# Gated cross-attention and sparse FFN on one core: w2 loaded once, and 203 unread matmuls among TensorE's first instructions

## The chip, the cores and the metric

The kernel runs on one core of one Trainium2 chip. Its engines are TensorE (PE, with its weight loads shown as PEld), VectorE (DVE), ScalarE (ACT), GpSimd (POOL) and the queue of SyncE (SP), which issues all the DMAs of this kernel. Each engine works through its own instructions strictly in the order written and waits on semaphores. The metric is the device time of one execution in microseconds (us); lower is better. TensorE's granted clock is given as a share of full speed: 1.00 is 2.4 GHz and 0.50 is 1.2 GHz.

## What is computed

Two residual steps on x of 32 x 64 x 512 (`_gelu`, `_silu` and the like of the reference's file are not used):

```python
q = einsum('oc,bcn->bon', Wq, Q) + bq      # Q = layernorm(x), 32 x 64 weights
k = einsum('oc,bcn->bon', Wk, K) + bk      # K = V = ctx
v = einsum('oc,bcn->bon', Wv, V) + bv
energy = einsum('bcn,bcm->bnm', q, k)      # 512 x 512 for each batch entry
out = gamma * einsum('bcm,bnm->bcn', v, softmax(energy)) + V
x = x + tanh(g_xattn) * out
xf = layernorm(x).reshape(2048, 512)
inter = xf @ c1_w.T @ c2_w.T               # rank 16, 1792 columns
idx = argmax(inter in 56 blocks of 32)     # one row picked in each block
h = relu(sum(w1[idx] * xf))
x = x + tanh(g_ffn) * (h @ w2t[idx])
```

The kernel does not gather: it computes all 1792 columns of `h`, masks those that were not picked, and multiplies by all of `w2t`.

## The kernel before

**Tiling.** A *pair* is two batch entries, 128 rows; there are 16 pairs, p = 0 to 15. A *tile* of the FFN is two pairs, 256 rows; there are 8 tiles, t = 0 to 7. In pairs and tiles most products are split into a high and a low half of lower precision, so each product is three matmuls (high by high, low by high, high by low).

**A pair's way.** `xn`, `xn_high` (ACT) and `xn_low` (POOL) prepare x, `ctx_high` (ACT) and `ctx_low` (POOL) the context. `proj_q`, `proj_k` and `proj_v` are PE's projections; `q_high`, `k_high` (ACT) and `q_low`, `k_low` (DVE) take q and k out of PSUM, `v_scale`, `v_high`, `v_low` take v. Four times a pair, i = 0 to 3: `energy` (PE, 2 matmuls), `energy_max` (DVE), `energy_exp` (ACT, two halves), `p_high` (ACT), `p_low` (DVE), and two DMA transposes, `turn_high` and `turn_low` (SP). `weigh_high` and `weigh_low` (PE, 16 and 8 matmuls) need all eight transposes. The reciprocal of the sums goes out to DRAM and back as rows (`recip_out`, `recip_in`). `normed` (DVE, the line of `att`) closes the attention; `residual` (POOL, res<-att,res), `res_stats`, `res_sum` (DVE), `res_power` (POOL), `y`, `y_high` (ACT) and `y_low` (POOL) make the second layer norm, and `turn_x2` transposes it.

**The FFN.** `rank` (PE, 12 matmuls) with `rank_high`, `rank_low` (the lines of `ts`) gives the rank-16 product; four times a pair, c = 0 to 3, `mask` (PE, 1 matmul) and `pick` (DVE, a maximum into `bmax` and a comparison into `eq`) find the chosen rows; `turn_mask` transposes them into `eqt`. A tile's `up` (PE, 14 blocks of 13 matmuls of 256 columns) needs `x2` and `eqt` of both of its pairs and, in tile 0, each block of w1 transposed; `relu` and `h_low` take the result, and `down` (PE, 84 matmuls of 512 columns) multiplies by w2. `up` and `down` use the two PSUM banks psF0 and psF1 in turn.

**Weights.** w1 and w2 come in 14 blocks of 128 x 512 in fp32 through a ring of six slots, `stage` (`SLOTS = 6`). For each w1 block ACT sums absolute values (`w1_sum`), DVE makes a scale (`w1_scale`), ACT and DVE or POOL split it (`w1_high`, `w1_low`), and SP transposes it (`turn_w1`). w2 is read twice: its 14 blocks go through the ring once for their largest value (`w2_sum`, then `w2_largest` on DVE, `w2_all` on POOL, which is an all-reduce over partitions, and `w2_scale` on DVE), and a second time to be split (`w2_high` on ACT; `w2_low` on DVE for even, on POOL for odd blocks). That makes 42 loads of 256 KB, `load_weights` 0 to 41. The first `down` waits for all 14 `w2_low`.

**What sets the order.** Each engine walks one list, `plan()`, sorted by a number written by hand beside every step (PAIR_FIRST, PAIR_SECOND, PAIR_ITEMS, PAIR_LAST, the TILE tables and WEIGHT_ITEMS, each shifted by a start from PAIR_AT or TILE_AT), and emits the steps that are its own. So the tables alone decide what stands behind what on an engine. In both orders the attention of pairs 0, 1 and 2 stands in PE's list ahead of the first `up`, and so do the `rank` and `mask` of pairs 0 and 1.

Of the kernel before, what the change touches and what calls it, by code (L numbers as in the profile page):

```python
# [44 lines left out]
PAIR_FIRST = [(-351.82, "power"), (-346.43, "ctx_high"), (-345.73, "stats"), (-338.18, "xn"),  # L45
              (-289.49, "stats_sum"), (-288.36, "ctx_low"), (-281.55, "proj_k"), (-237.64, "xn_high"),
              (-223.18, "z_ctx"), (-221.75, "xn_low"), (-194.81, "proj_q"), (-152.03, "q_high"),
              (-149.07, "k_high"), (-146.89, "q_low"), (-139.39, "k_low"), (-138.84, "proj_v"),
              (-119.13, "v_scale"), (-115.75, "z_add"), (-113.87, "energy", 0), (-100.75, "v_high"),
              (-96.96, "energy_max", 0), (-96.33, "v_low"), (-89.06, "energy_exp", 0), (-86.61, "energy", 1),  # L50
              (-85.02, "p_high", 0), (-77.56, "energy_max", 1), (-68.77, "energy", 2), (-66.08, "turn_v"),
              (-63.55, "p_low", 0), (-60.56, "energy_exp", 1), (-54.09, "turn_high", 0), (-50.91, "energy_max", 2),
              (-49.57, "p_high", 1), (-39.07, "turn_low", 0), (-38.16, "p_low", 1), (-26.5, "energy_exp", 2),
              (-22.55, "load"), (-14.76, "turn_low", 1), (-9.7, "energy", 3), (-7.95, "p_high", 2),
              (-6.31, "energy_max", 3), (-5.63, "energy_exp", 3), (-2.37, "turn_high", 1), (4.43, "recip"),
              (6.19, "p_high", 3), (8.24, "p_low", 2), (9.31, "turn_high", 2), (18.81, "recip_out"),
              (25.45, "turn_high", 3), (31.35, "weigh_high"), (32.41, "turn_low", 2), (34.56, "p_low", 3),
              (39.49, "recip_in"), (41.37, "turn_low", 3), (47.57, "weigh_low"), (63.64, "normed"),
              (72.46, "residual"), (73.28, "res_stats"), (73.33, "res_power"), (77.99, "y"), (78.07, "res_sum"),
              (78.11, "y_high"), (83.38, "y_low"), (87.37, "turn_x2"), (98.17, "rank"), (110.41, "rank_high"),  # L60
              (111.35, "rank_low"), (113.76, "mask", 0), (118.67, "pick", 0), (124.85, "mask", 1),
              (142.08, "pick", 1), (144.2, "mask", 2), (159.46, "pick", 2), (163.3, "mask", 3),
              (164.18, "pick", 3), (171.54, "turn_mask")]

PAIR_SECOND = [(-162.29, "stats"), (-162.12, "z_ctx"), (-159.21, "stats_sum"), (-150, "power"), (-92.22, "xn"),
               (-92.17, "ctx_high"), (-87.86, "xn_high"), (-86.9, "xn_low"), (-78.44, "proj_q"),
               (-72.58, "ctx_low"), (-70.57, "q_high"), (-69.92, "proj_k"), (-65.81, "z_add"), (-60.91, "q_low"),
               (-55.08, "proj_v"), (-47.4, "k_high"), (-43.45, "load"), (-38.42, "v_scale"), (-37.32, "k_low"),
               (-37.23, "v_high"), (-34.6, "energy", 0), (-33.49, "energy_max", 0), (-31.05, "energy_exp", 0),
               (-30.5, "v_low"), (-27.49, "p_high", 0), (-24.59, "energy", 1), (-24.37, "p_low", 0),  # L70
               (-24.07, "energy_max", 1), (-18.92, "turn_low", 0), (-17.73, "energy", 2),
               (-17.03, "energy_exp", 1), (-14.57, "energy_max", 2), (-11.91, "turn_high", 0),
               (-7.21, "energy_exp", 2), (-6.69, "p_high", 1), (-6.25, "energy", 3), (6.31, "turn_high", 1),
               (6.69, "p_high", 2), (6.8, "p_low", 1), (22.55, "energy_max", 3), (22.92, "turn_high", 2),
               (24.73, "energy_exp", 3), (25.52, "recip"), (33.83, "p_low", 2), (41.06, "turn_low", 1),
               (43.62, "recip_out"), (43.77, "turn_v"), (44.34, "p_high", 3), (45.07, "p_low", 3),
               (47.64, "turn_high", 3), (49.61, "turn_low", 2), (55.72, "turn_low", 3), (59.47, "weigh_high"),
               (60.84, "recip_in"), (63.81, "weigh_low"), (70.11, "normed"), (73.77, "residual"),
               (74.72, "res_stats"), (76.16, "res_sum"), (78.69, "res_power"), (79.11, "y_high"), (83.52, "y"),
               (85.8, "y_low"), (85.97, "turn_x2"), (90.85, "rank"), (91.1, "rank_high"), (94.3, "rank_low"),  # L80
               (95.05, "mask", 0), (97.21, "pick", 0), (97.6, "mask", 1), (98.02, "pick", 1), (98.17, "mask", 2),
               (102.6, "pick", 2), (107.7, "mask", 3), (108.62, "pick", 3), (111.48, "turn_mask")]

PAIR_ITEMS = [(-126.22, "load"), (-73.13, "ctx_high"), (-61.21, "ctx_low"), (-59.72, "stats"),
              (-57.5, "stats_sum"), (-51.74, "power"), (-35.35, "xn"), (-34.2, "xn_high"), (-31.12, "proj_k"),
              (-26.66, "k_high"), (-24.97, "z_ctx"), (-24.92, "xn_low"), (-24.11, "proj_q"), (-21.78, "q_high"),
              (-21.14, "k_low"), (-20.17, "q_low"), (-16.68, "z_add"), (-16.57, "proj_v"), (-16.45, "energy", 0),
              (-8.61, "v_scale"), (-3.83, "v_high"), (-0.36, "v_low"), (-0.05, "energy", 1),
              (2.36, "energy_max", 0), (4.31, "energy_exp", 0), (6.15, "turn_v"), (7.48, "energy_max", 1),
              (7.66, "energy", 2), (7.7, "p_high", 0), (8.46, "energy_exp", 1), (9.39, "p_high", 1),  # L90
              (12.89, "p_low", 0), (15.28, "turn_high", 0), (15.33, "energy_max", 2), (16.95, "p_low", 1),
              (17.36, "energy", 3), (18.92, "turn_low", 0), (20.37, "energy_exp", 2), (20.95, "turn_high", 1),
              (21.08, "energy_max", 3), (24.19, "p_high", 2), (26.03, "energy_exp", 3), (26.87, "turn_low", 1),
              (27.42, "p_low", 2), (28.8, "recip"), (28.97, "turn_high", 2), (31.03, "p_high", 3),
              (32.51, "turn_low", 2), (33.15, "recip_out"), (33.71, "p_low", 3), (35.12, "turn_high", 3),
              (35.39, "turn_low", 3), (39.27, "recip_in"), (45.33, "weigh_high"), (46.42, "weigh_low"),
              (50.06, "normed"), (55.36, "residual"), (57.04, "res_stats"), (57.49, "res_sum"),
# [1085 lines left out]
```

## Time and profile before

| what | value |
|---|---|
| time, median of 3 runs (lowest to highest) | 558.98 us (558.83 to 562.45) |
| the profiled execution's own time | 560.13 us |
| its span, first to last instruction | 558.0 us |
| PE busy | 474.6 us, 85% of the span |
| DVE busy | 424.8 us, 76% |
| ACT busy | 336.4 us, 60% |
| POOL busy | 183.6 us, 33% |
| mean granted clock of TensorE | 0.926 |
| DMA packets' time as a share of 16 engines' span | 66.8% |

Read it by stages and not by the averages: the span has a beginning in which the weights are prepared and the first pairs run, a long middle, and an end. Matmuls overlap, and the profile models their ends, so the step from one matmul's start to the next is a better price than its duration. An idle time carries in brackets what ended it.

### The profile page before, as it was taken

To read this page: it belongs to the slowest core of one execution; us is meant where nothing else is said; L and a number is where in the kernel's file an instruction comes from. 1 tells how busy PE (TensorE), PEld (TensorE's weight loads), DVE (VectorE), ACT (ScalarE), POOL (GpSimd) and SP (SyncE) were. 2 spreads that over 40 slices of the span, in tenths; PEclk is the share of its full clock that TensorE was granted. 3 is DMA by queue.
4 is the path that set the end of the run, shared out by engine and by line. 5 is a ranking of instruction groups with operands and counts; after the bars stand their busy time and mean duration, and the time that the engine had idled before them with its cause. 6 is when DMAs were issued, how large, how long until landed. Compare 5 with 4: busy or idle time off the path is not lost.

```text
span 558.0 us, 9301 instructions
## 1 busy us (share of the span) xinstructions
PE 474.6 (85%) x3140; PEld 297.5 (53%) x3140; DVE 424.8 (76%) x647; ACT 336.4 (60%) x624; POOL 183.6 (33%) x179
## 2 busy tenths in 40 slices
PE   2305535189999999999999999999999999999997
...
GB/s 241 215 195 219 183 252 189 140 189 209 172 143 151 158 144 129 154 140 142 126 157 122 161 118 165 122 160 115 150 78 184 94 153 76 168 73 37 20 1 38
DMA packets 220095, 79.27 MB, mean 142 GB/s; under 512 B 205584, under 2 KB 206224, under 8 KB 220048
## 3 DMA queue, kind: packets, MB, share of 16 engines
q1 hardware_dynamic: 220048, 78.68, 66.8%
...
## 4 chain that ended last, share of the span: by engine, by line
PE 61%; DVE 10%; DMA 8%; issue 6%; SPq 6%; ACT 5%; POOL 3%; DVEq 0%; POOLq 0%; ACTq 0%
PE psF L1126 8%; PE psF L1128 7%; PE psF L1127 7%; PE psF L1110 7%; PE psF L1111 6%; PE psF L1112 6%; PE psA L1057 4%; SPq L483 4%; PE ring L1040 3%; PE ring L1008 3%; DMA pt<-ph 3%; PE psM L1092 2%; DMA w1s<-w 2%; PE psF L1107 2%; PE psA L1067 2%
## 5 line engine op out<-in xcount | busy, mean ns | idle before, releaser
L1110 PE MATMUL psF<-x,w1s 128*128 128x256 f16 x448 | 122.3, 273 | 0.0
L1111 PE MATMUL psF<-x,w1s 128*128 128x256 f16 x448 | 122.1, 273 | 0.0
L1112 PE MATMUL psF<-x,w1s 128*128 128x256 f16 x448 | 122.1, 273 | 0.0
L688 ACT ACTIVATE pe<-ring,nmax 128x512 f32<-128x512 f32 x128 | 86.1, 679 | 17.2 <-DVE nmax L867 17.2
L1126 PE MATMUL psF<-w2h,hh 128*128 128x512 f16 x224 | 85.6, 382 | 0.9 <-DVE hl L973 0.9
L877 DVE SCALAR_TENSOR_TENSOR ph<-pe,ph 128x1024 f16<-128x1024 f32 x64 | 81.9, 1280 | 5.5 <-ACT ph L699 3.2
L867 DVE TENSOR_REDUCE nmax<-ring 128x2 f32<-128x1024 f32 x64 | 78.0, 1219 | 9.9 <-PE ring L1040 9.4
L1127 PE MATMUL psF<-w2h,hl 128*128 128x512 f16 x224 | 84.9, 379 | 0.0
L1128 PE MATMUL psF<-w2l,hh 128*128 128x512 f16 x224 | 84.9, 379 | 0.0
L699 ACT ACTIVATE ph<-pe 128x1024 f16<-128x1024 f32 x64 | 67.3, 1052 | 1.6 <-DMA pt<-ph 0.7
L747 ACT ACTIVATE hh<-psF 128x512 f16<-128x512 f32 x56 | 33.0, 590 | 57.7 <-PE psF L1112 57.5
L1040 PE MATMUL ring<-ks,qs 128*128 128x512 f32 x128 | 49.9, 476 | 12.1 <-ACT pe L688 8.9
L973 DVE SCALAR_TENSOR_TENSOR hl<-psF,hh 128x512 f16<-128x512 f32 x56 | 38.3, 684 | 26.1 <-ACT hh L747 26.1
L559 POOL TENSOR_TENSOR xs<-xn,xs 128x512 fp32r<-128x512 f32 x16 | 20.4, 1274 | 95.9 <-ACT xs L655 95.8
L1110 PEld LDWEIGHTS psF<-x,w1s 128*128 128x128 f16 x448 | 43.9, 98 | 11.4 <-issue 5.5
L573 POOL TENSOR_TENSOR res<-att,res 128x512 f32<-128x512 f32 x16 | 20.6, 1288 | 88.2 <-DVE att L889 88.2
L927 DVE TENSOR_TENSOR eq<-psM,bmax 128x496 fp8e4<-128x496 f32 x64 | 39.2, 613 | 10.4 <-DVE bmax L920 3.4
L1111 PEld LDWEIGHTS psF<-x,w1s 128*128 128x128 f16 x448 | 43.9, 98 | 5.5
L1112 PEld LDWEIGHTS psF<-x,w1s 128*128 128x128 f16 x448 | 43.8, 98 | 5.0
L920 DVE TENSOR_REDUCE bmax<-psM 128x16 f32<-128x512 f32 x64 | 39.4, 615 | 7.9 <-PE psM L1092 7.4
L1092 PE MATMUL psM<-c2s,ts 128*128 128x512 f32 x64 | 32.9, 514 | 11.6 <-DVE eq L927 9.4
L1126 PEld LDWEIGHTS psF<-w2h,hh 128*128 128x128 f16 x224 | 21.8, 97 | 35.5 <-issue 17.2
...
## 6 DMA issues: line engine op xcount, KB each, us to landing
...
pt<-ph SPq DMA_TRANSPOSE x128, 3.2
...
```

The costliest lines, as they stand in the source:

```text
L688: act(pe[:, n % ESLOTS, k, :], bank(7 * p + 3 + i)[:, k, :], ACT.Exp, bias=nmax[:, n % 4, k:k + 1], accum_out=ssum[:, p % 4, col:col + 1]) ...
L699: act(ph[:, n % HSLOTS, 0, :, :], pe[:, n % ESLOTS, :, :], ACT.Copy, scale=PSC).then_inc(s_phi, 1)
L867: eng.tensor_reduce(nmax[:, n % 4, :], bank(7 * p + 3 + i)[:, :, :], AX_X, ALU.max, negate=True).then_inc(s_emax, 1)
L877: eng.scalar_tensor_tensor(out=ph[:, n % HSLOTS, 1, :, :], in0=pe[:, n % ESLOTS, :, :], scalar=PSC, in1=ph[:, n % HSLOTS, 0, :, :], op0=AL ...
L1040: last = mm(bank(r)[:, k, :], qs[:, p % 2, b, n:n + P], ks[:, p % 2, b, :], start=True, stop=True)
L1092: mm(psM[:, 0:hi - lo], ts[:, :], c2s[:, lo:hi], start=True, stop=True).then_inc(s_mps, 1)
L1110: mm(o, w1s[:, 0, c, cols], xh, start=False, stop=False)
L1111: mm(o, w1s[:, 1, c, cols], xh, start=False, stop=False)
L1112: last = mm(o, w1s[:, 0, c, cols], xl, start=False, stop=(c == NC - 1))
L1126: mm(o, hh[:, u, cols], w2h[:, u, :], start=(u == 0), stop=False)
L1127: mm(o, hl[:, u, cols], w2h[:, u, :], start=False, stop=False)
L1128: last = mm(o, hh[:, u, cols], w2l[:, u, :], start=False, stop=(u == NU - 1))
```

## The change

Three edits go together.

1. **w2 is loaded once.** One tile `w2s` of 16 x 2 x 512 (fp16) takes the place of `w2h` and `w2l`. The raw fp32 block u is loaded into the place of block u + 2 of `w2s` and stays there; its high half is later written into place u, its low half beside it. The second 14 loads of w2 are gone (42 loads become 28), and the loads of w2 no longer pass through the ring, so they wait for nothing. The ring has five slots in place of six. What is new is a wait: `w2_high(u)` on ACT overwrites the raw block u - 2, so for u >= 2 it first waits for `w2_low(u - 2)`, which is on DVE for even and on POOL for odd u.
2. **203 unread matmuls.** `warm(n)` issues n matmuls of 128 x 128 by 512 columns (bf16) into psF1, which nothing reads before `up` overwrites it. They stand in 24 groups on PE, between the first projections and the first `up`; the first waits once for `tieb`, a cast on DVE. The largest groups are 38 (ahead of `rank` of pair 0), 25 (ahead of `rank` of pair 1), 17 (ahead of `energy` 1 of pair 2), 15 (ahead of `c1_turn`), 11 (between `energy` 0 and 1 of pair 0), and 10 twice (ahead of `proj_v` of pair 0 and of `proj_q` of pair 1).
3. **All the order tables are new**, so every engine's order moves.

```diff
-SLOTS = 6
+SLOTS = 5
+SPARE = 2
...
+WARM_ITEMS = [(-155.042, "warm", 10), (-120.732, "warm", 11), (-88.852, "warm", 3), (-72.672, "warm", 7), (-37.512,
+              "warm", 15), (-21.142, "warm", 10), (-13.172, "warm", 5), (-0.172, "warm", 7), (16.958, "warm", 4),
...
-    out = [(beat, name, *part) for beat, name, *part in WEIGHT_ITEMS]
+    out = [(beat, name, *part) for beat, name, *part in WEIGHT_ITEMS + WARM_ITEMS]
...
-        w2h, w2l = sb("w2h", [P, NU, N], F16), sb("w2l", [P, NU, N], F16)
+        w2s = sb("w2s", [P, NU + SPARE, 2, N], F16)
...
+            return w2s[:, u + SPARE, :, :].rearrange("p h n -> p (h n)").bitcast(F32)
...
-            wloads = [(w1, u) for u in range(NU)] + [(w2, u) for u in range(NU)] * 2
-
             def load_weights(n):
-                if n < len(wloads):
-                    src, u = wloads[n]
+                u = n % NU
+                if n < NU:
                     if n >= SLOTS:
-                        wait_weights(eng, n - SLOTS)
-                    eng.dma_start(stage[:, n % SLOTS, :], src[u]).then_inc(s_w[n % SLOTS], 16)
+                        w1_split(eng, n - SLOTS)
+                    eng.dma_start(stage[:, n % SLOTS, :], w1[u]).then_inc(s_w[n % SLOTS], 16)
+                elif n < 2 * NU:
+                    eng.dma_start(w2_raw(u), w2[u]).then_inc(s_w2in[u], 16)
...
             def w2_high(u):
-                n = 2 * NU + u
-                eng.wait_ge(s_w[n % SLOTS], 16 * (n // SLOTS + 1))
+                eng.wait_ge(s_w2in[u], 16)
                 eng.wait_ge(s_gc, 7)
-                act(w2h[:, u, :], stage[:, n % SLOTS, :], ACT.Copy, scale=w2scale[:, u:u + 1]).then_inc(s_w2hi, 1)
+                if u >= SPARE:
+                    w2_split(eng, u - SPARE)
+                act(w2s[:, u, 0, :], w2_raw(u), ACT.Copy, scale=w2scale[:, u:u + 1]).then_inc(s_w2hi, 1)
...
+            def warm(n):
+                eng.wait_ge(s_split, 1)
+                for _ in range(n):
+                    mm(psF[1][:, :], tieb[:, :], tieb[:, :].unsqueeze(1).broadcast_to([P, N // P, P]), start=True, stop=True)
```

The order moves at every place; three are shown. The line numbers of the changed kernel are higher by 5 to 11.

First, POOL around the all-reduce `w2_all` (gmax<-gmax). Before, `ctx_low` of pair 3 stands between it and `residual` of pair 1:

```order
L605 ISA gmax<-gmax 128x1
L553 ISA
L553 TENSOR_TENSOR cs<-ct,cs 128x512
L573 TENSOR_TENSOR res<-att,res 128x512
L543 TENSOR_TENSOR rstd<-rstd,half 128x1
L545 TENSOR_SCALAR rstd<-mv,rstd 128x1
L582 TENSOR_TENSOR rrstd<-rrstd,half 128x1
```

In the changed kernel:

```order
L610 ISA gmax<-gmax 128x1
L578 ISA
L578 TENSOR_TENSOR res<-att,res 128x512
L558 TENSOR_TENSOR cs<-ct,cs 128x512
L587 TENSOR_TENSOR rrstd<-rrstd,half 128x1
```

`residual` of pair 1 is now the first thing behind the all-reduce, and `ctx_low` of pair 3 comes after it.

Second, DVE from `rank_low` of pair 1 (ts) to the last `pick` of pair 1, with `p_low` of pair 2, i = 3 (ph), a `w2_low` (w2l, now w2s) and `k_low` of pair 3 (ks) among them. Before:

```order
L909 SCALAR_TENSOR_TENSOR ts<-psM,rinv,ts 128x128
L967 SCALAR_TENSOR_TENSOR w2l<-stage,w2scale,w2h 128x512
L920 TENSOR_REDUCE bmax<-psM 128x16
L927 TENSOR_TENSOR eq<-psM,bmax 128x8x62
L920 TENSOR_REDUCE bmax<-psM 128x16
L927 TENSOR_TENSOR eq<-psM,bmax 128x8x62
L877 SCALAR_TENSOR_TENSOR ph<-pe,ph 128x1024
L920 TENSOR_REDUCE bmax<-psM 128x16
L927 TENSOR_TENSOR eq<-psM,bmax 128x8x62
L841 SCALAR_TENSOR_TENSOR ks<-ring0,bkc,ks 32x1024
L920 TENSOR_REDUCE bmax<-psM 128x8
L927 TENSOR_TENSOR eq<-psM,bmax 128x4x62
```

In the changed kernel, where `rank_low` and a reciprocal stand just ahead of the first row:

```order
L926 TENSOR_REDUCE bmax<-psM 128x16
L933 TENSOR_TENSOR eq<-psM,bmax 128x8x62
L883 SCALAR_TENSOR_TENSOR ph<-pe,ph 128x1024
L926 TENSOR_REDUCE bmax<-psM 128x16
L933 TENSOR_TENSOR eq<-psM,bmax 128x8x62
L973 SCALAR_TENSOR_TENSOR w2s<-w2s,w2scale 128x512
L926 TENSOR_REDUCE bmax<-psM 128x16
L933 TENSOR_TENSOR eq<-psM,bmax 128x8x62
L926 TENSOR_REDUCE bmax<-psM 128x8
L933 TENSOR_TENSOR eq<-psM,bmax 128x4x62
L847 SCALAR_TENSOR_TENSOR ks<-ring0,bkc,ks 32x1024
```

`p_low` and `w2_low` now stand one behind each of the first two picks, and `k_low` of pair 3 behind the last pick.

Third, PE from the masks of pair 1 to the first `up` (psF0<-eqt,tieb). Before:

```order
L1092 MATMUL psM<-c2s,ts 128x512 x2
L1008 MATMUL ring0<-cs,wkh 128x512 x4
L1008 MATMUL ring0<-cs,wkl 128x512 x2
L1092 MATMUL psM<-c2s,ts 128x512
L1008 MATMUL ring1<-xs,wqh 128x512 x4
L1008 MATMUL ring1<-xs,wql 128x512 x2
L1092 MATMUL psM<-c2s,ts 128x256
L1057 MATMUL psA<-pt,vt 64x512 x16
L1067 MATMUL psA<-pt,vt 64x512 x8
L1027 MATMUL ring1<-cs,wvh 128x512
L1028 MATMUL ring1<-cs,wvh 128x512
L1029 MATMUL ring1<-cs,wvl 128x512
```

Behind these stand two matmuls of `energy` of pair 3 and then `up`. In the changed kernel, from the first mask of pair 1 on (psF1<-tieb are the unread matmuls):

```order
L1103 MATMUL psM<-c2s,ts 128x512
L1014 MATMUL ring0<-cs,wkh 128x512 x4
L1014 MATMUL ring0<-cs,wkl 128x512 x2
L1020 MATMUL psF1<-tieb 128x512 x2
L1103 MATMUL psM<-c2s,ts 128x512
L1020 MATMUL psF1<-tieb 128x512 x6
L1103 MATMUL psM<-c2s,ts 128x512
L1014 MATMUL ring1<-xs,wqh 128x512 x4
L1014 MATMUL ring1<-xs,wql 128x512 x2
L1020 MATMUL psF1<-tieb 128x512 x2
L1103 MATMUL psM<-c2s,ts 128x256
L1068 MATMUL psA<-pt,vt 64x512 x16
```

The rest of `weigh`, two unread matmuls and `proj_v` of pair 3 follow, then `up`; the two matmuls of `energy` of pair 3 now stand inside `up`.

## Rows read from the trace of the kernel before

**Rows 1.** Stretches: length, then busy us (instructions) per engine, granted clock, DMA share, GB/s.

```profile
0.00:126.45 126.45, 51.80 (x194) 26.69 (x194) 84.16 (x148) 87.12 (x174) 61.88 (x55) 0.68 0.86 203
126.45:160.00 33.55, 31.56 (x255) 23.70 (x255) 31.70 (x52) 25.89 (x47) 23.05 (x19) 1.00 0.87 186
160.00:390.00 230.00, 230.00 (x1594) 145.54 (x1593) 206.05 (x301) 154.85 (x280) 70.91 (x78) 1.00 0.69 140
```

**Rows 2.** PE in order of time, first pairs: start, us, instruction [idle before <-releaser].

```profile
10.62 1.22 PE L1008 MATMUL ring<-cs,wkh 64*128 64x512 f32 x4 [10.62 <-POOL cs L553]
...
20.21 0.63 PE L1028 MATMUL ring<-cs,wvh 128*128 128x512 f32 x1
20.64 0.63 PE L1029 MATMUL ring<-cs,wvl 128*128 128x512 f32 x1
```

**Rows 3.** PE in order of time: rank of pair 1, weigh of pair 2, the first up.

```profile
110.63 0.29 PE L1079 MATMUL psM<-x,c1h 128*128 128x128 f16 x1 [2.13 <-DMA x<-yh]
...
120.80 3.59 PE L1057 MATMUL psA<-pt,vt 128*64 128x512 f16 x16
...
126.45 0.28 PE L1107 MATMUL psF<-eqt,tieb 128*128 128x256 fp8e4 x1
```

**Rows 4.** PE in order of time in the middle, at granted clock 1.00.

```profile
263.56 1.92 PE L1057 MATMUL psA<-pt,vt 128*64 128x512 f16 x16
...
269.73 0.38 PE L1126 MATMUL psF<-w2h,hh 128*128 128x512 f16 x1
269.94 0.38 PE L1127 MATMUL psF<-w2h,hl 128*128 128x512 f16 x1
```

**Rows 5.** Stretches of 5 us, columns as in rows 1.

```profile
30.00:35.00 5.00, 0.52 (x2) 0.08 (x1) 3.71 (x5) 3.84 (x10) 2.97 (x2) 0.71 0.93 169
...
115.00:120.00 5.00, 4.63 (x14) 2.23 (x14) 3.82 (x6) 3.45 (x5) 4.77 (x3) 0.50 0.76 149
...
125.00:130.00 5.00, 5.00 (x42) 4.04 (x39) 4.46 (x10) 3.13 (x6) 2.04 (x2) 1.00 0.85 267
```

**Rows 6.** POOL in order of time around the all-reduce.

```profile
90.65 0.38 POOL L605 PARTITION_ALL_REDUCE gmax<-gmax  x1 [5.45 <-DVE gmax L949]
99.09 1.27 POOL L553 TENSOR_TENSOR cs<-ct,cs 128x512 fp32r<-128x512 f32 x1 [8.06 <-issue]
100.44 1.26 POOL L573 TENSOR_TENSOR res<-att,res 128x512 f32<-128x512 f32 x1
```

**Rows 7.** DVE in order of time between rank_low and the last pick of pair 1.

```profile
112.53 0.35 DVE L909 SCALAR_TENSOR_TENSOR ts<-psM,rinv,ts 128x128 fp32r<-128x128 f32 x1 [0.62 <-ACT ts L719]
...
116.17 0.69 DVE L920 TENSOR_REDUCE bmax<-psM 128x16 f32<-128x512 f32 x1 [0.89 <-PE psM L1092]
...
117.60 1.22 DVE L877 SCALAR_TENSOR_TENSOR ph<-pe,ph 128x1024 f16<-128x1024 f32 x1
...
120.27 1.28 DVE L841 SCALAR_TENSOR_TENSOR ks<-ring,bkc,ks 32x1024 fp32r<-32x1024 f32 x1
```

**Rows 8.** SP's queue in order of time: start, us of issue, kind, count.

```profile
122.59 1.24 SPq L516 DMA_TRANSPOSE eqt<-eq  x1
123.88 4.04 SPq L449 DMA_DIRECT2D stage<-in_w  x5
```

**Rows 9.** PE in order of time: a wait behind the first up.

```profile
156.66 0.28 PE L1107 MATMUL psF<-eqt,tieb 128*128 128x256 fp8e4 x1 [0.32 <-DMA w1s<-w]
```

**Rows 10.** Groups of instructions in 0 to 126.45 us: count, busy us, mean ns.

```profile
L737 ACT ACTIVATE w<-stage,rscale 128x512 f16<-128x512 f32 x14 | 9.9, 716 | 3.1 <-DMA w1s<-w 2.9
...
L724 ACT ACTIVATE junk<-stage 128x512 fp8e4<-128x512 f32 x14 | 8.7, 622 | 1.3 <-DMA stage<-in_w 1.0
...
L612 POOL TENSOR_SCALAR stage<-stage,w2scale 128x512 f32<-128x512 f32 x3 | 5.9, 1951 | 2.8 <-ACT w2h L743 2.6
...
L614 POOL TENSOR_TENSOR w2l<-stage,w2h 128x512 f16<-128x512 f32 x3 | 3.5, 1158 | 0.2
```

**Rows 11.** DMA issues of the whole run: KB each, median us to landing.

```profile
eqt<-eq SPq DMA_TRANSPOSE x16, 2.7
```

More of the change, by code:

```diff
@@ L42 @@
 RES = 6
[L45 to L97, printed above, removed]
-              (59.25, "res_power"), (65.56, "y"), (66.25, "y_high"), (67.05, "y_low"), (73.6, "turn_x2"),
-              (78.3, "rank"), (82.13, "rank_high"), (83.93, "rank_low"), (85.26, "mask", 0), (87.51, "pick", 0),
-              (92.58, "mask", 1), (96.22, "pick", 1), (100.4, "mask", 2), (103.66, "pick", 2), (108.63, "mask", 3),
-              (110.42, "pick", 3), (116.26, "turn_mask")]
@@ L233, in plan @@
+WEIGHT_ITEMS = [(-441.94, "w1_sum", 0), (-432.11, "w1_sum", 1), (-259.21, "w1_scale", 0), (-241.74, "w1_high", 0),
[14 rows of a table added]
+                (27.14, "c2_high"), (27.27, "load_weights", 13), (32.08, "load_weights", 14),
[22 rows of a table added]
 def plan():
-    out = [(beat, name, *part) for beat, name, *part in WEIGHT_ITEMS]
+    out = [(beat, name, *part) for beat, name, *part in WEIGHT_ITEMS + WARM_ITEMS]
     out += [(beat + PAIR_AT[p], name, p, *part) for p in range(PAIRS) for beat, name, *part in PAIR_TABLES[p]]
@@ L321, in build @@
         s_w1t = [sem(f"w1t{i}") for i in range(WSLOTS)]
+        s_w2in = [sem(f"w2in{u}") for u in range(NU)]
         s_gc, s_gall, s_w2hi, s_w2sc, s_w2mx, s_w2lo, s_w2lp = (
@@ L799, in c1_scale @@
             def c1_scale():
+                eng.wait_ge(s_more, 16 * NMORE)
                 raw = hraw[:, 4 * P:4 * P + N]
@@ L1125, in down @@
                 cols = slice(j * P, (j + 1) * P)
-                mm(o, hh[:, u, cols], w2h[:, u, :], start=(u == 0), stop=False)
-                mm(o, hl[:, u, cols], w2h[:, u, :], start=False, stop=False)
-                last = mm(o, hh[:, u, cols], w2l[:, u, :], start=False, stop=(u == NU - 1))
+                mm(o, hh[:, u, cols], w2s[:, u, 0, :], start=(u == 0), stop=False)
+                mm(o, hl[:, u, cols], w2s[:, u, 0, :], start=False, stop=False)
+                last = mm(o, hh[:, u, cols], w2s[:, u, 1, :], start=False, stop=(u == NU - 1))
                 if u == NU - 1:
@@ L1133, in _ @@
                   "proj_v": proj_v, "energy": energy, "weigh_high": weigh_high, "weigh_low": weigh_low, "rank": rank,
-                  "mask": mask, "up": up, "down": down})
+                  "mask": mask, "up": up, "down": down, "warm": warm})
 def kernel(**inputs):
```

202 lines of the change are left out of this document (121 added, 81 removed), and 113 rows, old and new, of tables (TILE_FIRST, TILE_ITEMS, TILE_LAST, WEIGHT_ITEMS).

## The prediction

> **What bounds the kernel now.** I cut the span at the first `up`, at 126.45 us, since PE's idle time lies almost wholly ahead of it [rows 1, 3]. From 0 to 126.45 PE is busy 51.80 us and idle 74.65, at a mean granted clock of 0.68; DVE and ACT are busy 84.16 and 87.12 us, so no engine is full. This beginning is a chain of waits that passes from engine to engine: pair 0's attention, then pair 1's, its second layer norm, `rank`, four masks and picks, the transpose `eqt`, `up`. From 126.45 to 160 PE has 33.55 - 31.56 = 1.99 us of idle time, and from 160 to 390 none, at clock 1.00. So the time is the moment of the first `up`, plus PE's remaining work at full clock, plus a few waits. The attention of pairs 0, 1 and 2 stands ahead of that moment in both orders, so the remaining work is the same, and an earlier first `up` is worth what it is earlier by. I price that moment.
>
> **Removed loads of w2.** The 14 second loads are issued in the old order from about when `w2_scale` is known; the longest piece is five of them, 4.04 us of SP's queue [rows 8]. It stands behind `eqt`, which was issued at 122.59 the moment the last pick was done, so nothing on the way to the first `up` stood behind it, and behind the first `up` PE works without a gap while SP catches up. I cost the removal at nothing. If PE's work did not cover it, 4 us would come back. The five slots hold back only w1's loads; all 14 w1 blocks are needed no sooner than the first `up`. Also nothing.
>
> **The added wait.** `w2_high(u)` now waits for `w2_low(u - 2)`. On ACT, `rank_high` of pair 1 and the last `p_high` of pair 2 are queued behind `w2_high(3)`, which waits for POOL's block 1: 1.95 + 1.16 = 3.1 us behind `y_low` of pair 1 [rows 10]. In the same time `y_low` must be transposed (the same kind of transpose lands after 2.7 us [rows 11]) and `rank` must run, 1.90 us before from its start to `rank_low` [rows 3, 7]. The two ways end within a microsecond of each other, so the wait costs 0, at most 1.
>
> **The unread matmuls.** No row shows one. The nearest are 512-column matmuls with full operands: from one start to the next 0.43 us at 1.2 GHz [rows 2] and 0.21 at 2.4 GHz [rows 4]. So 203 of them take 43 us at full clock and 87 at half, and the idle time that they are to fill is 74.65 us. What they can give is the clock: `weigh_high` took 3.59 us at half and 1.92 at full [rows 3, 4]. Which will it be? PE was busy 4.63 of the 5 us from 115 at clock 0.50, and had 1.00 from 125 on; with 0.52 us of work in 5 it fell, from 30 to 35 [rows 5]. Groups of 11 to 38 beside the real work make long busy stretches, so I take full clock from about 25 us on, half for the first group of ten.
> The Trainium skill, "TensorE: Matmul & The Clock Gate", section "HAM oscillation", speaks against counting on it: work in bursts between waits starts cold each time. By that rule alone each group would be paid at half clock, the case that I price below as the slower rival. The fall from 30 to 35 us agrees with it; the rise by 125 shows the way out.
>
> **The terms, up to the first `up`.**
> - *Up to the all-reduce: -1.5.* ACT's list has 10 `w1_high` and 14 `w1_sum` ahead of pair 0's last `p_high` before, 7 and 10 now: 3 x 0.72 + 4 x 0.62 = 4.6 us less [rows 10]. Against it, DVE now does the first two picks of pair 0 ahead of pair 1's last `p_low`, at 1.43 each (116.17 to 117.60) [rows 7]: 2.9 us. And the first group of ten stands ahead of `proj_v` of pair 0, 10 x 0.43 = 4.3 us at half clock, of which PE's wait there for q and k hides most. Between -4.6 (nothing given back) and +4.3 (the group uncovered, the lead lost) I take -1.5, close to 2.9 - 4.6.
> - *POOL: -1.35.* The all-reduce starts at 90.65 and POOL takes up work again at 99.09; `residual` of pair 1 came at 100.44, behind a `ctx_low` [rows 6]. Now it is first. Bounds: -1.35, and 0 if `att` of pair 1 comes so late that POOL waits for it.
> - *`rank` to the last pick: -2.8.* 12 matmuls of 128 columns are three 512s: 1.28 us at half, 0.64 at full: -0.64. On DVE the stretch from 112.53 to the issue of `eqt` at 122.59 loses `k_low` of pair 3, 1.28 us, now behind the last pick, and the wait of 0.89 for the second mask, since `p_low` (1.22) now stands there [rows 7, 8]. Bounds: -2.8, and -1 if the mask waits only move.
> - *Behind it: `up` follows both `eqt` and PE's list.* `eqt` would be issued at 122.59 - 1.5 - 1.35 - 2.8 = 116.9 and land 2.7 later, at 119.6 [rows 11]. PE took 5.65 us from `weigh` of pair 2 to `up` (120.80 to 126.45); at full clock 1.67 less, two unread matmuls more, and the two matmuls of `energy` of pair 3, as many columns, less: 3.98. `weigh` follows the last mask, one pick (I take 1 us for its half size) ahead of the issue of `eqt`: 115.9 + 3.98 = 119.9.
>
> So the first `up` is at 119.9, 6.55 us earlier. What covers a delay there is gone: both ways end together.
>
> **Behind the first `up`.** The two moved matmuls come back, 2 x 0.21 = +0.4. Of the 1.99 us of waits from 126.45 to 160, the one for the last block of w1 (0.32) goes, since blocks 12 and 13 are now transposed ahead of the first `up`, and with the five loads gone from SP perhaps another: -1.0, between 0 and -2 [rows 1, 9]. In the middle PE has no idle time to lose, and DVE is busy 206.05 of 230 us, so a worse order could only cost: 0, at most +4.
>
> Sum: -6.55 + 0.4 - 1.0 = -7.1 us. The profiled execution's own time is 560.13 us (its span is 558.0); it becomes 553.0. The median of the runs is 558.98, 1.15 less than the profiled time, so I forecast 558.98 - 7.1 = 551.9 us.
>
> **The rivals.**
> - *The first `up` hardly moves* (chance 0.28). The lead of pair 0 is used up by the two picks and the first group (+1.5 against the sum), and `att` of pair 1 is late for POOL (+1.35), so only 2.8 and part of the clock are left: 555.5 to 561. For it: in the old order pair 1 waits for the all-reduce whatever pair 0 does. Against it: the -2.8 needs neither.
> - *Much more* (0.13). All of the 4.6 us reaches pair 1 and PE's waits behind the first `up` vanish: -7.1 - 3.1 - 1.0 = -11.2, so 547.8, and some us less if the faster PE shortens waits that I left at their old length. For it: 74.65 us of waits leave room. Against: the chain is mostly ACT, DVE, POOL and DMA.
> - *Slower: the unread matmuls make PE the bound of the beginning* (0.14). Place: PE, where each group stands ahead of a real matmul. PE's first input is there at 10.62 [rows 2], and its own work is 51.80, so 203 matmuls fit before 126.45 if one takes on average less than (126.45 - 10.62 - 51.80) / 203 = 0.315 us. At half clock throughout, 0.43, the first `up` comes at 10.62 + 51.80 + 87 = 149 and the time is about 581; at 0.35 it is 133.5 and 566. It is slower by over 1% from a mean of about 0.35. For it: a clock of 0.68 on average before. Against: rows 5, and the groups are themselves the work that raises the clock.
>
> **How the numbers follow.** The forecast case (549 to 555.5 us) has 0.45. Below 549 lies 0.13, 555.5 to 561 holds 0.28, above 561 lies 0.14. The range for 8 in 10 is 546 to 561: it leaves out about 0.06 below and 0.14 above; the sums of the bounds are -11.2 (547.8) and +4.3 - 1 + 0.4 = +3.7 (562.7), and its ends lie close to them. About 1% (5.6 us) is what a measurement of this kernel can tell from no change: faster means under 553.4, slower over 564.6. Under 553.4 lie all of the 0.13 and some 0.33 of the 0.45: faster 0.46. Above 564.6 lies 0.11 of the last rival; the rest is 0.43.
>
> **What would show it.** In the new profile: a first `up` at about 120 us; granted clock at 1.00 in most slices from 25 us on, with unread matmuls 0.21 us apart; POOL's `residual` of pair 1 directly behind the all-reduce, at 96 to 98; `eqt` of pair 1 issued at about 117 and landed just before `up`; no wait of PE for a block of w1; and no idle PE from 160 to 390. I am wrong in the first term if `residual` of pair 1 is not earlier than 99, in the clock if unread matmuls are 0.43 apart behind 25 us, and in the cover of the added wait if ACT stands at `w2_high(3)` while `rank` of pair 1 is done. I am wrong in the frame itself if the first `up` moves and the end does not move with it.

## The result and the profile after

| what | before | changed kernel |
|---|---|---|
| time, median of 6 runs (lowest to highest) | 559.57 us (558.83 to 562.45) | 565.62 us (564.05 to 566.73) |
| the profiled execution's own time | 560.13 us | 565.24 us |
| its span | 558.0 us | 563.1 us |
| PE, DVE, ACT, POOL busy | 474.6, 424.8, 336.4, 183.6 us | 512.3, 427.7, 339.3, 189.9 us |
| mean granted clock | 0.926 | 0.979 |

The ratio is 1.0102, with a 95% interval of 1.008 to 1.0123: 6 us slower, where 7 us faster was forecast. The profiled execution of the kernel before has one of its lower clocks: of the 89 executions of it that were timed beside the runs below, 27 had a mean granted clock under 0.94, and in the three sets their medians were 0.5, 1.6 and 2.2 us longer than those of the rest. The stretches, cut at the new first `up` (columns as in [rows 1]):

```profile
0.00:130.92 130.92, 86.46 (x395) 39.48 (x395) 85.69 (x148) 88.09 (x175) 66.41 (x56) 0.91 0.85 184
130.92:164.50 33.58, 32.94 (x262) 24.15 (x262) 32.34 (x51) 25.62 (x45) 21.09 (x18) 1.00 0.55 110
164.50:390.00 225.50, 224.78 (x1557) 140.96 (x1555) 200.85 (x293) 149.95 (x267) 70.25 (x72) 1.00 0.70 140
```

The clock rose from 0.68 to 0.91 ahead of the first `up`, the waits of the second stretch fell from 1.99 to 0.64 us, and the middle has 0.72 us of idle time. TensorE got most of what the change was to give it. But the first `up` comes at 130.92 and not at 126.45 [rows 3]. POOL in order of time shows why:

```profile
85.93 1.57 POOL L602 TENSOR_SCALAR stage<-stage,rscale 128x512 f32<-128x512 f32 x1 [7.41 <-ACT w L741]
87.58 1.16 POOL L604 TENSOR_TENSOR w<-stage,w 128x512 f16<-128x512 f32 x1
88.82 2.20 POOL L571 TENSOR_TENSOR res<-res,xt 128x512 f32<-128x512 f32 x1
96.91 0.38 POOL L610 PARTITION_ALL_REDUCE gmax<-gmax  x1 [5.89 <-issue]
104.64 1.25 POOL L578 TENSOR_TENSOR res<-att,res 128x512 f32<-128x512 f32 x1 [7.36 <-issue]
```

The all-reduce starts at 96.91, 6.26 us later than in [rows 6], and `residual` of pair 1 (res<-att,res) follows at 104.64, 4.2 later. What it needs was there long before. This is DVE: the last `p_low` of pair 1, the first and the last instruction of the group that makes `gmax`, then `att` of pair 1:

```profile
88.68 1.21 DVE L883 SCALAR_TENSOR_TENSOR ph<-pe,ph 128x1024 f16<-128x1024 f32 x1
89.81 1.24 DVE L951 TENSOR_SCALAR rinv<-rexp 128x14 int32<-128x14 int32 x1
...
91.29 0.17 DVE L955 TENSOR_REDUCE gmax<-w2q 128x1 f32<-128x14 f32 x1
...
98.58 1.12 DVE L895 SCALAR_TENSOR_TENSOR att<-psA,vsc,rows 128x512 f32<-128x512 f32 x1 [1.91 <-PE psA L1078]
99.62 0.14 DVE L959 TENSOR_SCALAR gmax<-gmax 128x1 f32<-128x1 f32 x1
```

`gmax` is ready at 91.46 and the all-reduce stands 5.45 us longer. `att` is done at 99.70 and the result of the all-reduce is used at 99.62, 2.71 us behind its start, and POOL stands 5 us longer again. POOL's two idle times beside the all-reduce are marked "issue": nothing that the profile shows is waited for. In [rows 6] the first of them lasted 5.45 us too, from 85.20 on, and was put down to `gmax`, which happened to come (90.37) when it ended (90.65). From the end of the last POOL instruction ahead of the all-reduce to the next one behind it there are 13.89 us before and 13.62 now. What moved is the start of that stretch: `z_add` of pair 2 (res<-res,xt) stands behind `w1_low` 13 (L602, L604), which waits for `w1_high` 13, which ACT reaches behind most of its w2 sums:

```profile
83.90 0.63 ACT L735 ACTIVATE junk<-w2s 128x512 fp8e4<-128x512 f32 x1
...
85.05 0.70 ACT L741 ACTIVATE w<-stage,rscale 128x512 f16<-128x512 f32 x1
```

The order of both kernels has an instruction without operands (ISA) directly ahead of the all-reduce and one directly behind it.
PE behind that, and SP's issue of both `eqt`:

```profile
100.29 5.57 PE L1020 MATMUL psF<-tieb 128*128 128x512 bf16 x25
115.15 0.29 PE L1090 MATMUL psM<-x,c1h 128*128 128x128 f16 x1 [9.29 <-DMA x<-yh]
...
117.66 0.79 PE L1103 MATMUL psM<-c2s,ts 128*128 128x512 f32 x1 [0.19 <-DVE ts L915]
...
120.43 0.99 PE L1103 MATMUL psM<-c2s,ts 128*128 128x512 f32 x1
...
123.44 0.91 PE L1103 MATMUL psM<-c2s,ts 128*128 128x512 f32 x1
...
130.92 0.28 PE L1118 MATMUL psF<-eqt,tieb 128*128 128x256 fp8e4 x1
```

```profile
124.67 3.96 SPq L521 DMA_TRANSPOSE eqt<-eq  x2
```

The 25 unread matmuls run at full clock (0.22 each), then PE stands 9.29 us, and `rank` of pair 1 and the first masks run at half clock as before.

### The profile page after: what moved, and what is told of

It reads as the page before. It is cut to its first block, busy times and chain, and to the rows that moved or that the text cites. A ratio compares the mean times of both kernels' runs of the same rounds, so it can differ in the third digit from the quotient of the medians.

```text
span 563.1 us, 9691 instructions
## 1 busy us (share of the span) xinstructions
PE 512.3 (91%) x3343; PEld 309.9 (55%) x3343; DVE 427.7 (76%) x647; ACT 339.3 (60%) x624; POOL 189.9 (34%) x179
## 4 chain that ended last, share of the span: by engine, by line
PE 58%; DVE 6%; DMA 4%; issue 3%; SPq 2%; POOL 1%; ACT 1%; DVEq 0%; POOLq 0%; ACTq 0%
PE psF L1137 7%; PE psF L1139 7%; PE psF L1138 7%; PE psF L1121 6%; PE psF L1123 6%; PE psF L1122 6%; PE ring L1051 4%; DMA pt<-ph 4%; PE psA L1068 3%; PE ring L1014 2%; DVE ph L883 2%; PE psA L1078 2%; PE psM L1103 2%; PE psF L1118 2%; SPq L488 2%
## 5 line engine op out<-in xcount | busy, mean ns | idle before, releaser
L883 DVE SCALAR_TENSOR_TENSOR ph<-pe,ph 128x1024 f16<-128x1024 f32 x64 | 85.7, 1339 | 11.5 <-DMA pt<-ph 8.3
L1137 PE MATMUL psF<-w2s,hh 128*128 128x512 f16 x224 | 85.4, 381 | 0.0
L1138 PE MATMUL psF<-w2s,hl 128*128 128x512 f16 x224 | 84.9, 379 | 0.0
L1139 PE MATMUL psF<-w2s,hh 128*128 128x512 f16 x224 | 84.9, 379 | 0.0
L578 POOL TENSOR_TENSOR res<-att,res 128x512 f32<-128x512 f32 x16 | 22.3, 1394 | 118.9 <-DVE att L895 111.6
L564 POOL TENSOR_TENSOR xs<-xn,xs 128x512 fp32r<-128x512 f32 x16 | 22.0, 1375 | 108.0 <-ACT xs L660 107.9
L1020 PE MATMUL psF<-tieb 128*128 128x512 bf16 x203 | 52.5, 406 | 3.7 <-DVE tieb L795 3.7
L1051 PE MATMUL ring<-ks,qs 128*128 128x512 f32 x128 | 47.6, 453 | 7.2 <-DVE vw L866 4.3
L1137 PEld LDWEIGHTS psF<-w2s,hh 128*128 128x128 f16 x224 | 21.8, 97 | 31.6 <-issue 12.0
```

What stands on the lines that cost most here:

```text
L883: eng.scalar_tensor_tensor(out=ph[:, n % HSLOTS, 1, :, :], in0=pe[:, n % ESLOTS, :, :], scalar=PSC, in1=ph[:, n % HSLOTS, 0, :, :], op0=AL ...
L1020: mm(psF[1][:, :], tieb[:, :], tieb[:, :].unsqueeze(1).broadcast_to([P, N // P, P]), start=True, stop=True)
L1051: last = mm(bank(r)[:, k, :], qs[:, p % 2, b, n:n + P], ks[:, p % 2, b, :], start=True, stop=True)
L1137: mm(o, hh[:, u, cols], w2s[:, u, 0, :], start=(u == 0), stop=False)
L1138: mm(o, hl[:, u, cols], w2s[:, u, 0, :], start=False, stop=False)
L1139: last = mm(o, hh[:, u, cols], w2s[:, u, 1, :], start=False, stop=(u == NU - 1))
```

## The experiments

The runs were timed in three sets, each with the kernel before beside it (559.37, 559.89 and 558.47 us), so the ratios compare better than the times. A profile shows one execution, and executions of one kernel lie up to 6 us apart: the profile of e1 is the longest of its ten executions (562.68 us), those of e4 and e8 are the shortest of theirs (553.99 and 555.72).

The theory (A): POOL's way through the all-reduce costs a fixed stretch that begins when its list gets there, and the new order gets there 5.8 us later. The rivals: (B) the unread matmuls delay real work; (C) the added wait, the five slots or ACT's order.

**e1, one step off POOL.** `w1_low` 13 is made by DVE, behind `w2_largest`:

```diff
-        W1_POOL = (1, 3, 5, 7, 9, 11, 13)
+        W1_POOL = (1, 3, 5, 7, 9, 11)
...
-(151.38, "w1_low", 13), (153.96, "w2_largest"),
+(153.97, "w1_low", 13), (153.96, "w2_largest"),
```

> The changed kernel with one step elsewhere: the low half of w1 block 13 (w1_low 13) is made by DVE behind w2_largest and no longer by POOL ahead of the all-reduce. Theory A (POOL's way through the all-reduce is a fixed stretch): from the end of the last POOL instruction ahead of the all-reduce to the start of the next one behind it POOL needed 13.89 us before (85.20 to 99.09) and 13.62 us in the changed kernel (91.02 to 104.64), so what counts is when that last instruction, z_add of pair 2, ends. It is held by w1_low 13 (85.93 to 88.74). Without it z_add follows z_ctx (ends 82.34 on ACT) and ends near 84.6; POOL could go on at 98.2, so residual of pair 1 starts with the end of its att, near 99.8 in place of 104.64. First up at about 126, time 565.6 - 4.8 = 561 us, ratio to before about 1.002. Rival B (the 203 unread matmuls delay the real ones): no change, 565 to 566 us. Rival C (the added wait, or ACT's order, makes pair 1 late): no change, 565 to 566 us.

Measured: 560.32 us, ratio 1.0012 (0.9992 to 1.0031). POOL:

```profile
82.87 1.27 POOL L571 TENSOR_TENSOR res<-res,xt 128x512 f32<-128x512 f32 x1 [3.96 <-issue]
90.08 0.68 POOL L610 PARTITION_ALL_REDUCE gmax<-gmax  x1 [5.95 <-DVE gmax L955]
99.96 1.25 POOL L578 TENSOR_TENSOR res<-att,res 128x512 f32<-128x512 f32 x1 [9.20 <-issue]
```

One 2.7 us step off POOL's list gives back 5 us, with the unread matmuls, the five slots and the added wait all still there, so rival C falls for these 5 us. The idle time behind the all-reduce is longer here (9.20, though `att` was done at 97.27), so the stretch is not quite fixed: 15.8 us from POOL's last instruction ahead to the next one behind.

**e2, no all-reduce on POOL.** One PE transpose of the broadcast column, and a maximum on DVE; the two instructions without operands go with the all-reduce:

```diff
-                eng.partition_all_reduce(gmax[:, 1:2], gmax[:, 0:1], P, RMAX).then_inc(s_gall, 1)   # POOL
...
+                eng.transpose(psF[0][:, 0:P], gmax[:, 0:1].broadcast_to([P, P]), idf[:, :]).then_inc(s_gall, 1)   # PE
...
+                eng.tensor_reduce(gmax[:, 1:2], psF[0][:, 0:P], AX_X, ALU.max).then_inc(s_gall, 1)   # DVE, w2_scale
```

> The changed kernel with the all-reduce over partitions taken off POOL: PE transposes the broadcast column gmax into psF0 (one instruction of 128 x 128, behind the 17 unread matmuls, where PE waits anyway) and DVE takes the maximum of a row inside w2_scale. Theory A: POOL has no stretch of 13.6 us at all; residual of pair 1 starts at the end of att of pair 1 (99.70), 4.9 us earlier; first up at about 126, time about 560.7 us, ratio 1.002. If the all-reduce itself is the long part and not what stands around it, e1 would stay near 565 and only this run would gain. Rivals B and C: 565 to 566 us.

Measured: 560.6 us, ratio 1.0015 (0.9995 to 1.0035). POOL now waits for `att` alone and goes on as soon as it is there. PE shows what is late next: `weigh` of pair 1 stands behind `energy` 1 of pair 2, which waits for DVE.

```profile
89.14 2.20 POOL L571 TENSOR_TENSOR res<-res,xt 128x512 f32<-128x512 f32 x1
100.13 1.28 POOL L578 TENSOR_TENSOR res<-att,res 128x512 f32<-128x512 f32 x1 [8.79 <-DVE att L889]
```

```profile
93.93 1.22 PE L1051 MATMUL ring<-ks,qs 128*128 128x512 f32 x2 [1.77 <-DVE vw L860]
95.08 2.84 PE L1068 MATMUL psA<-pt,vt 128*64 128x512 f16 x16
```

**e3, no unread matmuls** (`WARM_ITEMS = []`, the rest as in the changed kernel).

> The changed kernel without the 203 unread matmuls (24 groups); everything else in its order. Theory A: POOL's list and ACT's list set when the all-reduce can start, and the unread matmuls have only made pair 0 earlier (its rank at 72.73, before 78.04); without them TensorE is at half clock again up to the first up, steps of pair 0 and 1 come later, time 565 to 569 us. Rival B: they delay the real matmuls; without them the first up comes earlier than 130.92 and the time falls below 562 us.

Measured: 567.08 us, ratio 1.0131 (1.0103 to 1.016), which overlaps the changed kernel's (1.008 to 1.0123). `rank` of pair 0 and the first `up` are where they were with the 203 matmuls (72.73 and 130.92):

```profile
72.66 0.27 PE L1085 MATMUL psM<-x,c1h 128*128 128x128 f16 x1 [14.14 <-DMA x<-yh]
...
130.91 0.28 PE L1113 MATMUL psF<-eqt,tieb 128*128 128x256 fp8e4 x1
```

Rival B falls for the time of the changed kernel. And pair 0's lead (78.04 before) is the new order's, not the clock's: my expectation had that wrong too.

**e4, the same reduction in the kernel before** (the edit of e2, between `weigh_high` and `weigh_low` of pair 1).

> The kernel before with the all-reduce over partitions taken off POOL in the same way (PE transposes the broadcast column gmax into psF0 between weigh_high and weigh_low of pair 1, DVE takes the maximum). Theory A: there too residual of pair 1 waited for POOL (100.44), since att of pair 1 was done at 96.1; now it starts at about 96.2, 4.2 us earlier, and the first up comes at about 122.2: 559.6 - 4.2 = 555.4 us, ratio 0.9925. If pair 1 was not held by POOL, 559 to 560 us.

Measured: 557.19 us, ratio 0.9957 (0.9932 to 0.9983): half of the gain that I expected, but faster than both kernels, and with e8 the fastest of all that ran. In its profile, an execution 3.2 us shorter than the median, `residual` comes 5.3 us earlier than in [rows 6], the first `up` 4.65:

```profile
95.15 1.26 POOL L573 TENSOR_TENSOR res<-att,res 128x512 f32<-128x512 f32 x1 [5.80 <-DVE mv L821]
```

```profile
121.80 0.27 PE L1107 MATMUL psF<-eqt,tieb 128*128 128x256 fp8e4 x1 [0.41 <-issue]
```

With the all-reduce off POOL in both orders, the new one (e2) is still 0.6% slower than the old one (e4), some 3 us, and the intervals do not overlap (0.9995 to 1.0035, and 0.9932 to 0.9983). So POOL's stretch is most of the 6 us, but not all that the new order lost against the forecast.

**e5, e2 with `weigh` of pair 1 first** (`weigh_high` and `weigh_low` at 72.709 in PAIR_SECOND, in place of 78.4 and 79.71).

> The kernel of run e2 (changed kernel, all-reduce on PE and DVE) with weigh_high and weigh_low of pair 1 ahead of energy 1 of pair 2 in PE's list; in e2 they stand behind it, and energy 1 waits until 93.93 for v_low of pair 2, so weigh of pair 1 ran from 95.08 to 98.8 and att from 98.83, 3.9 us later than in the kernel before (94.97). Theory A2 (with POOL free, the late att of pair 1 is the second thing that keeps the new order from gaining): weigh starts when the last transposes land, near 92.5 to 94, att near 96, residual of pair 1 near 97.3 in place of 100.13; first up near 122.8 in place of 125.62, time 557 to 558 us in place of 560.6. If att of pair 1 is not on the path: 560 to 561 us.

Measured: 559.6 us, ratio 0.9993 (0.9974 to 1.0011): some 1 us less than e2 where 2.6 to 3.6 were expected, and the intervals overlap. `weigh` runs 2.6 us earlier, from 92.49 to 95.3, but `att` stands behind two steps of other pairs on DVE:

```profile
95.25 0.68 DVE L820 BATCH_NORM_STATS2 stat<-xt 128x6 f32<-128x512 f32 x1
95.97 1.23 DVE L867 TENSOR_REDUCE nmax<-ring 128x2 f32<-128x1024 f32 x1
...
97.43 1.14 DVE L889 SCALAR_TENSOR_TENSOR att<-psA,vsc,rows 128x512 f32<-128x512 f32 x1
```

**e6, w2 once in the old order** (the first edit, no unread matmuls, the old tables but for the load of block 5 and for `w2_low` 0 and 2 on DVE, which stand earlier so that the added wait closes no circle).

> The kernel before with the first edit alone: w2 loaded once, ring of five slots, the added wait; the old order tables (load 5 as a step, since the setup now loads five blocks; w2_low 0 and 2 earlier on DVE, without which the added wait would close a circle), no unread matmuls. The prediction costs the removal at nothing and the added wait at 0 to 1 us: 559 to 560.5 us, ratio 1.000 to 1.002. Rival: the missing 3.5 MB of loads make DMA and SP's queue free and the beginning shorter: below 557. Rival: five slots hold back w1 or the added wait stops ACT: above 562.

Measured: 571.15 us, ratio 1.0208 (1.0189 to 1.0228). This is the second rival of the expectation, and by far the largest effect of all. SP stands at loads whose slot is not free (the same loads took 1.08 and 1.05 us before), and `proj_q` of pair 1 comes at 49.87 in place of 42.05:

```profile
17.61 4.48 SPq L449 DMA_DIRECT2D stage<-in_w  x3
...
23.41 7.41 SPq L449 DMA_DIRECT2D stage<-in_w  x2
```

**e7, unread matmuls added to e4**, in 18 groups ahead of PE's waits. (The edit and the trace have 209 of them, and not the 202 that the expectation names.)

> The kernel of run e4 (the kernel before, all-reduce on PE and DVE) with 202 unread matmuls in 18 groups, each sized below PE's wait in the trace of e4 at full clock (45 ahead of rank of pair 0, 40 ahead of proj_q of pair 1, the rest 2 to 18). What the clock alone is worth when POOL does not hold pair 1: by the steps of e4 that stand on the path and ran at half clock (rank of pair 1 0.64, four masks 4 x 0.3, weigh of pair 2 0.6) 2.4 us, first up near 119.4, time 554.5 to 555.5 us. If the beginning is a chain of ACT, DVE, POOL and transposes on which TensorE's speed hardly counts: 556.5 to 557.5 us. If unread matmuls delay real ones: above 558.5 us.

Measured: 559.95 us, ratio 1.0008 (0.9989 to 1.0027): 2.8 us slower than e4, though `rank` of pair 1 starts at nearly the same moment (106.95; 106.49 in e4) and all four masks run at full clock. In its profile the last transposes of pair 2 land late, and `weigh` of pair 2 waits for them and runs at half clock again:

```profile
118.96 3.62 PE L1064 MATMUL psA<-pt,vt 128*64 128x512 f16 x16 [2.75 <-DMA pt<-ph]
...
125.52 0.28 PE L1114 MATMUL psF<-eqt,tieb 128*128 128x256 fp8e4 x1
```

Why the transposes are late there is open.

**e8, two PSUM banks for the masks of pair 1 in e4** (masks 1 and 3 in psF0; `k_low` of pair 3 behind the last pick).

> The kernel of run e4 with the masks 1 and 3 of pair 1 in psF0 and no longer in psM, so that a mask no longer waits for the comparison of the one before it, and k_low of pair 3 behind the last pick of pair 1. The prediction took 2.8 us off the stretch from rank to the last pick by moving k_low and p_low; theory A3: that stretch is a circle mask, maximum, comparison, mask through one PSUM bank, 2.4 us each time (mask starts 108.80, 111.20, 113.60 in e4), which moving other DVE work does not shorten. With two banks DVE alone sets it: eqt of pair 1 issued near 116.2 in place of 118.45, first up 1 to 2 us earlier than 121.80, time 555 to 556 us. If DVE, not the bank, sets it: no change, 557 us.

Measured: 557.52 us, ratio 0.9967 (0.9945 to 0.9989), as e4. The second mask follows the first by 0.59 us in place of 2.40, so the circle was real:

```profile
110.41 0.79 PE L1097 MATMUL psM<-c2s,ts 128*128 128x512 f32 x1 [0.84 <-DVE ts L908]
111.00 0.63 PE L1097 MATMUL psF<-c2s,ts 128*128 128x512 f32 x1
```

From `rank_low` to the end of the last pick there are 8.4 us (110.01 to 118.43) in place of 10.0 (108.39 to 118.43). How much of that the bank gave is not separated, since `k_low` (1.28 us) left the stretch in the same edit. And `eqt` is issued at 119.33, 0.9 us behind the pick, since SP is still issuing the rows of the reciprocal and a load ahead of it:

```profile
117.47 1.18 SPq L507 DMA_DIRECT2D rows<-spare  x2
118.70 0.58 SPq L454 DMA_DIRECT2D stage<-in_w  x1
119.33 1.24 SPq L521 DMA_TRANSPOSE eqt<-eq  x1
```

**e9, e2 without the unread matmuls.**

> The kernel of run e2 (changed kernel, all-reduce on PE and DVE) without the 203 unread matmuls. In e2 POOL no longer covers a slow TensorE, so here the clock must show if it counts: weigh of pair 1 is on the path there (95.08 to 98.78 at a mixed clock; at half clock 5.5 us in place of 3.7, +1.8) and two of the four masks (+0.3 each) with weigh of pair 2 (+1.0). If the clock counts: 562.5 to 564 us in place of 560.6. If the unread matmuls gain nothing: 560 to 561 us. If they delay real work, as run e7 against e4 would have it (+2.8 us): 558 to 559 us.

Measured: 560.5 us, ratio 1.0025 (1.0006 to 1.0045): the same as e2 within the intervals. Ahead of 125 us the clock is 0.78 in place of 0.96, and the first `up` comes no later (124.76; 125.62 in e2).

**e10, e5 with `normed` of pair 1 directly behind `energy_max` 0 of pair 2, and `w2_high` 3 behind `rank_high` of pair 1.**

> The kernel of run e5 with two steps moved: normed of pair 1 on DVE directly behind energy_max 0 of pair 2 (in e5 weigh of pair 1 is done at 95.27 and att starts at 97.43, behind a bn_stats and energy_max 1 of pair 2), and w2_high 3 on ACT behind rank_high of pair 1 (in e5 it stood 1.32 us at the added wait while rank was done, and rank_high started 1 us late). If the place of these steps in the lists is what is left of the loss: residual of pair 1 near 96.6 in place of 98.74, rank_high 0.9 earlier, first up near 121.7 in place of 124.45, time 556.5 to 557.5 us. If the transposes and loads on SP's queue set the first up by now: 559 to 560 us.

Measured: 558.76 us, ratio 0.9993 (0.9973 to 1.0013), no gain on e5, though `att` of pair 1 starts 0.7 us earlier (96.72). The loss moves to pair 2: its last `p_low` waits for ACT, which waits for a transpose, and the second pick stands behind it.

```profile
113.30 0.68 DVE L927 TENSOR_TENSOR eq<-psM,bmax 128x496 fp8e4<-128x496 f32 x1
114.90 1.30 DVE L877 SCALAR_TENSOR_TENSOR ph<-pe,ph 128x1024 f16<-128x1024 f32 x1 [0.92 <-ACT ph L698]
```

**e11, e6 with six slots** (the sixth in a part of `hh` that is free until the first `relu`).

> The kernel of run e6 (old order, w2 loaded once, no unread matmuls) with six slots in the ring again; the sixth lies in the part of hh that nothing uses before the first relu. e6 took 571.15 us, 11.3 more than before. Theory: SP's queue stands at a load whose slot is not free (4.48 us at 17.61 and 7.41 us at 23.41 in e6) and with it the transposes behind it; proj_q of pair 1 came at 49.87 in place of 42.05. With six slots proj_q of pair 1 is back near 42 and the time at 559 to 561 us. Rival: the added wait or the changed transfers of w2 cost it: 568 to 572 us.

Measured: 560.16 us, ratio 1.0028 (1.0006 to 1.005). `proj_q` of pair 1 is back at 41.88. The ring was the cause of e6, 10 to 11 us of it; w2 loaded once, with its wait, costs about 1.6 us in the old order (0.3 to 2.8 by the interval).

**e12, e10 without the unread matmuls.**

> The kernel of run e10 without the 203 unread matmuls: the same question as e9 where pair 1 goes first in every list. If the clock counts, 1.5 to 3 us more than e10; if the unread matmuls gain nothing, the same as e10; if they delay real work, 1 to 3 us less than e10.

Measured: 560.95 us, ratio 1.0036 (1.0017 to 1.0054), 2.2 us more than e10, with intervals that do not overlap. Here the unread matmuls are worth something.

## Why the prediction was wrong

The frame held: the first `up` moved by +4.47 and the span by +5.1, and in all 14 kernels the span less the first `up` lies between 429.7 and 434.2 us (before: 431.55). The terms, in the moments of the chain:

| stretch | before | forecast | measured |
|---|---|---|---|
| start of the all-reduce | 90.65 | 89.15 | 96.91 |
| from there to `residual` of pair 1 | 9.79 | 8.44 | 7.73 |
| to `rank` of pair 1 | 10.19 | 10.19 | 10.51 |
| to the issue of `eqt` of pair 1 | 11.96 | 9.16 | 12.24 |
| to the first `up` | 3.86 | 2.96 | 3.53 |
| first `up` | 126.45 | 119.9 | 130.92 |

(`eqt` of pair 1 is issued at 127.39, the end of the pair of issues at 124.67 less the 1.24 us of one.)

- **"Up to the all-reduce: -1.5"** failed, by 7.8 of the 11 us, and outside its bounds of -4.6 to +4.3. I asked what ACT and DVE have ahead of `gmax`, and not what POOL has ahead of the all-reduce. The row that I quoted gave POOL's wait as one for `gmax`; the all-reduce needs both that and its own 5.5 to 6.2 us behind POOL's last instruction, and the two ended within 0.3 us of each other. Runs e1, e2 and e4 show it. The part on `gmax` was wrong too. The seven ACT steps counted as 4.6 us less leave only pair 0's path: ahead of the last w2 sum ACT has the same steps in both orders, all 14 `w1_sum` and all 14 `w1_high` among them. That sum was 1.7 us earlier (87.86, before 89.56), but on DVE `p_low` of pair 1 stood ahead of the group that makes `gmax`, so the group started where it had before (89.81; 89.78). Its first instruction then took 1.24 us and not 0.17, and `gmax` came 1.1 us later. (Of the two picks priced there, one stood ahead of that `p_low` before, too.)

```profile
89.78 0.17 DVE L945 TENSOR_SCALAR rinv<-rexp 128x14 int32<-128x14 int32 x1 [0.22 <-ACT junk L731]
```

- **"POOL: -1.35"** was right in kind: `residual` directly behind, 2.06 less.
- **"`rank` to the last pick: -2.8"** failed, by 3.1 us. Each mask writes the PSUM bank that the comparison before it reads, so mask, maximum, comparison and the next mask are a circle of 2.4 us (masks at 112.93, 115.34 and 117.74 before): other DVE work beside it was mostly free, and moving it gave nothing. In the changed kernel the masks came 2.5 to 3.0 us apart, with six unread matmuls at half clock (121.22 to 123.44) ahead of the third, and the 0.64 us for `rank` at full clock did not come. e8 broke the circle, and SP's queue was next.
- **"The clock"** was half right: 1.00 from 25 to 60 us, but 0.89 and 0.78 in the next two stretches of 30 us, and at half for `rank` and three masks of pair 1, behind the 9.29 us in which PE stood once its 25 unread matmuls were done. The Trainium skill, "TensorE: Matmul & The Clock Gate", section "HAM oscillation", says that bursts between waits start cold, and this trace agrees for that place (`rank` 0.107 us from one 128-column matmul to the next, behind those 9.29 us). But the price of it was misjudged on both sides: e3 and e9 lose nothing that clears the noise without the unread matmuls, e12 2.2 us, and e7 is 2.8 us slower with them. Nor was 0.68 the old order's only clock: ahead of the first `up` e4, e6 and e11 had 0.82, 0.80 and 0.81 without one unread matmul.
- **The slower rival** named PE as the bound (0.14). The slower outcome came, by another mechanism: unread matmuls ran 0.22 to 0.23 us apart in every group of ten or more but the first (0.44), and the first `up` did not depend on them (e3). A rival that no part of the text had was POOL's list ahead of the all-reduce.
- **The first rival** had another part: "`att` of pair 1 is late for POOL". In e2, without the all-reduce on POOL, `residual` follows `att`, which starts at 98.83 (94.97 before), and the new order is no faster than the kernel before. But e5 and e10 start `att` at 97.43 and 96.72 and gain nothing that clears the noise, so it is only one of the things that hold the first `up` there; the rest of the 2 to 3 us to e4 is not settled.
- **"The five slots ... Also nothing"** may hold in the new order, which moves the loads (six slots in it were not tried; e2 with five takes 560.6 us). In the old one they cost 10 to 11 us (e6, e11): I asked when a w1 block is needed, and not what stands behind its load on SP.
- **The added wait** cost little: in the changed kernel `w2_high` 3 ran from 116.24 to 116.96 and `rank_high` of pair 1 started 0.2 us later behind its `rank` than before. "Behind the first `up`" was -1.35 in waits (forecast -1.0), yet the rest of the span grew by 0.6; that 1.2 us against the forecast is not settled.

**Open:** why the old order with unread matmuls (e7) is slower than without, and how much of 13.6 us is the all-reduce itself (at most 2.7) and how much each side of it. That the two instructions around it make up the rest is likely from their places and the size of the first idle time, but an all-reduce without them was not tried; e2 and e4 took all three away together.
